# Filter net in edge order as small jobs within LayerNorm and the first attention pass, kept in DRAM

### What does this kernel compute?

```python
# layer 0, for every edge (src, dst): logits = q[src]·k[dst] + two biases,
# softmax over the edges of each dst, agg = segment_sum(v[src] * a), then Wo, LayerNorm, MLP
# layer 1:
xs = x[:, :C] @ (W_in2f_s / sqrt(C));  xv = (x[:, C:] as (n, C, 3)) @ W_in2f_v / sqrt(C)
sj, vj = xs[idx_j], xv[idx_j]                       # one gathered node row per edge
Yv = Y1_SCALE * r_ij / norm(r_ij)
h = softplus(f_ij @ Wf1 + bf1) - log 2              # filter net: f_ij is E x 20, h is E x 128
W = (h @ Wf2 + bf2) * rcut_ij                       # one filter row per edge; 4 x 128 of it are used
m_s = [sj * Y0, (vj . Yv) / sqrt(3)] * W[:, :2F]
m_v = [sj * Yv, vj * Y0] * W[:, 2F:4F]
agg = segment_sum([m_s, m_v], idx_i)                # 8 components of 128 for each node
# then two small projections and a residual
```

### Which lines change?

The filter net is now computed in the order in which edges are stored, before anything of the graph is needed. It is cut into 120 jobs: T transposes the 20 features of 4 x 125 edges, H makes their hidden rows, W makes the 512-wide filter rows of 125 edges. Ten jobs run within the first LayerNorm, 24 after V, and the other 86 are spread over the first pass, four for each of its 22 quads of chunks. Each W job is stored to `w_table` in DRAM (80 x 125 rows of 2 KB). The scattered edge record shrinks from 26 to 6 words and carries the edge's number, by which filter rows are gathered later: 40 chunks ahead of the edge stage, 44 within it. The edge stage runs over the chunks once with whole node rows of 2 KB; ScalarE takes three of the seven products and the first part of the dot product; two of the eight components are kept in SBUF and summed in a second, short pass of TensorE over all chunks. The 20 warming matmuls ahead of the first pass are gone.

```diff
...
+    JOBS = [(kind, g, 0) for g in range(2) for kind in "TH"]
+    for g in range(EG):
+        more = g + 2 < EG
+        JOBS += [("W", g, 0), ("W", g, 1)] + [("T", g + 2, 0)] * more + [("W", g, 2), ("W", g, 3)] + [("H", g + 2, 0)] * more
+    FIRST_JOBS, EARLY_JOBS, QUAD_JOBS = 10, 34, 4
+    WS = 3
+    WR = 40
+    XR = 6
...
+        x_table = dram("x_table", [N, D])
+        w_table = dram("w_table", [EC, EP, FW])
...
+            def store_filters(jobs):
+                for n in jobs:
+                    kind, g, j = JOBS[n]
+                    if kind != "W":
+                        continue
+                    c = w_job(g, j)
+                    sp.wait_ge(S("job_sb"), n + 1)
+                    for a, b in pieces(EP):
+                        sp.dma_start(w_table[c, a:b, :], w_st[c % WS][a:b, :]).then_inc(S(f"st_w{c % WS}"), 16)
+            store_filters(range(FIRST_JOBS))
...
+            store_filters(range(FIRST_JOBS, EARLY_JOBS))
...
+            reload(1)
+            pool.wait_ge(S("ld_slots1"), 16)
+            for b in range(WS):
+                pool.wait_ge(S(f"st_w{b}"), w_stored(b))
+            pool.wait_ge(S("wo_mm"), NT)
+            pool.wait_ge(S("tr_ps"), len(WO_STEPS))
+            pool.wait_ge(S("h0_read"), NT)
+            def filters_in(c):
+                pool.indirect_dma_start(
+                    out=w_buf(c), out_offset=None, in_=w_table[:, :, :].rearrange("c p f -> (c p) f"),
+                    in_offset=bass.IndirectOffsetOnAxis(ap=slots1[:, c, 2:3].bitcast(I32), axis=0)
+                ).then_inc(S(f"w_in{c % WR // 8}"), 16)
+            for c in range(WR):
+                if c == W_LATE:
+                    pool.wait_ge(S("w1_mm"), FT)
+                filters_in(c)
+            pool.wait_ge(S("st_x"), 16 * TILE_PIECES)
+            for c in range(CH):
+                if c >= XR:
+                    pool.wait_ge(S("m_done"), c - XR + 1)
+                pool.indirect_dma_start(
+                    out=xg[:, c % XR, :, :].rearrange("p j f -> p (j f)"), out_offset=None, in_=x_table[:, :],
+                    in_offset=bass.IndirectOffsetOnAxis(ap=slots1[:, c, 1:2].bitcast(I32), axis=0)
+                ).then_inc(S(f"x_in{c % XR // 2}"), 16)
+                if c >= XR and c - XR + WR < CH:
+                    filters_in(c - XR + WR)
...
+            def filter_jobs(jobs):
+                for n in jobs:
+                    kind, g, j = JOBS[n]
+                    last = waiting.pop() if waiting else None
+                    bank = PS[:, 6 + n % 2, :]
+                    act.wait_ge(S("job_ps"), n + 1)
+                    if kind == "T":
+                        act.activation(f20_t[:, g % 2, :], bank[0:4 * NRBF, 0:EP], ACT.Copy).then_inc(S("job_sb"), 1)
+                    elif kind == "H":
+                        if g:
+                            act.wait_ge(S("h_sb"), g)
+                        act.activation(za, bank[:, 0:4 * EP], ACT.Abs, bias=bf1[:, :]).then_inc(S("z_abs"), 1)
+                        act.activation(zr, bank[:, 0:4 * EP], ACT.Relu, bias=bf1[:, :]).then_inc(S("job_sb"), 1)
+                        act.wait_ge(S("z_abs"), g + 1)
+                        act.activation(za, za, ACT.Exp, scale=-1.0).then_inc(S("z_exp"), 1)
+                        waiting.append(g)
+                    else:
+                        c = w_job(g, j)
+                        if c >= WS:
+                            act.wait_ge(S(f"st_w{c % WS}"), 32 * (c // WS))
+                        act.activation(w_st[c % WS][0:EP, :], bank[0:EP, :], ACT.Copy, scale=rcut[:, c:c + 1]
+                                       ).then_inc(S("job_sb"), 1)
+                    if last is not None:
+                        act.wait_ge(S("z_exp"), last + 1)
+                        act.activation(za, za, ACT.Ln, bias=1.0).then_inc(S("z_ln"), 1)
...
+            filter_jobs(range(FIRST_JOBS, EARLY_JOBS))
+            quad_out(0)
+            quad_out(1)
+            for k in range(QUADS0):
+                for half in range(2):
+                    filter_jobs(quad_jobs(k, half))
+                if k < QUADS0 - 3:
+                    quad_out(k + 2)
+                elif k == QUADS0 - 2:
+                    quad_out(k + 1)
+            filter_jobs(LATE_JOBS)
...
+            dot_first(0)
+            for c in range(CH):
+                if c + 1 < CH:
+                    dot_first(c + 1)
+                act.wait_ge(S("t_done"), c + 1)
+                for i in range(3):
+                    ins = act.activation(M[:, c % 3, 2 + i, :], M[:, c % 3, 0, :], ACT.Copy, scale=unit(c, i))
+                ins.then_inc(S("tu_done"), 1)
...
+            def hidden(g):
+                dve.wait_ge(S("z_ln"), g + 1)
+                dve.scalar_tensor_tensor(out=hid[g % 2], in0=za, scalar=-LOG2, in1=zr, op0=ALU.add, op1=ALU.add
+                                         ).then_inc(S("h_sb"), 1)
...
+            hidden_of(range(FIRST_JOBS, (FIRST_JOBS + EARLY_JOBS) // 2))
             slot_data(0)
+            hidden_of(range((FIRST_JOBS + EARLY_JOBS) // 2, EARLY_JOBS))
...
+            for c in range(CH):
+                W = w_buf(c).rearrange("p (b f) -> p b f", b=4)
+                x = xg[:, c % XR, :, :]
+                m = M[:, c % 3, :, :]
+                u = [slots1[:, c, 3 + i:4 + i] for i in range(3)]
+                dve.wait_ge(*x_landed(c))
+                dve.wait_ge(*w_landed(c))
+                if c >= 3:
+                    dve.wait_ge(S("agg1_mm"), c - 2)
+                dve.tensor_tensor(out=m[:, 0:2, :], in0=W[:, 0:2, :], in1=x[:, 0:1, :].to_broadcast([P, 2, C]), op=ALU.mult
+                                  ).then_inc(S("t_done"), 1)
+                dve.wait_ge(S("dot_a"), c + 1)
+                dve.scalar_tensor_tensor(out=m[:, 5, :], in0=x[:, 2, :], scalar=u[1], in1=m[:, 5, :],
+                                         op0=ALU.mult, op1=ALU.add).then_inc(S("dot"), 1)
+                one_hot(c)
+                dve.wait_ge(S("dot"), 2 * c + 1)
+                dve.scalar_tensor_tensor(out=x[:, 0, :], in0=x[:, 3, :], scalar=u[2], in1=m[:, 5, :],
+                                         op0=ALU.mult, op1=ALU.add).then_inc(S("dot"), 1)
+                dve.tensor_tensor(out=vector_kept(c), in0=x[:, 2:4, :], in1=W[:, 3:4, :].to_broadcast([P, 2, C]),
+                                  op=ALU.mult)
+                dve.wait_ge(S("dot"), 2 * c + 2)
+                dve.tensor_tensor(out=m[:, 5:7, :], in0=W[:, 2:4, :], in1=x[:, 0:2, :], op=ALU.mult).then_inc(S("m_done"), 1)
...
+            def job_out(n):
+                kind, g, j = JOBS[n]
+                bank = PS[:, 6 + n % 2, :]
+                if n >= 2:
+                    pe.wait_ge(S("job_sb"), n - 1)
+                if kind == "T":
+                    ins = pe.transpose(bank[0:4 * NRBF, 0:EP], f20[:, 4 * g:4 * g + 4, :].rearrange("p c f -> p (c f)"),
+                                       ident[0:EP, 0:EP])
+                elif kind == "H":
+                    pe.wait_ge(S("job_sb"), JOBS.index(("T", g, 0)) + 1)
+                    for a in range(4):
+                        ins = pe.matmul(bank[:, a * EP:(a + 1) * EP], wf1[:, a, :], f20_t[:, g % 2, :], start=True, stop=True)
+                else:
+                    pe.matmul(bank[0:EP, :], ones_b[:, 0:EP], bf2[:, :], start=True, stop=False)
+                    pe.wait_ge(S("h_sb"), g + 1)
+                    ins = pe.matmul(bank[0:EP, :], hid[g % 2][:, j * EP:(j + 1) * EP], wf2[:, :], start=False, stop=True)
+                ins.then_inc(S("job_ps"), 1)
...
             pe.wait_ge(S("v_rows"), NT)
+            filter_jobs(range(FIRST_JOBS, EARLY_JOBS))
             pe.wait_ge(S("edge_consts"), 1)
             pe.wait_ge(S("pick_done"), 1)
             pe.wait_ge(S("slots_ready"), 1)
-            for n in range(WARM):
-                pe.matmul(PS[:, n % 2, :], ident_b[:, :], pick[:, 0, 0:4, :].rearrange("p h n -> p (h n)"), start=True, stop=True)
             transpose_quad(0)
...
                     spread(2 * k + i, i, k % LR)
+                    filter_jobs(quad_jobs(k, i))
...
-            def filter_rows(g):
-                r = g % 2
-                if g >= 2:
-                    pe.wait_ge(S("ft_sb"), g - 1)
-                for a in range(G4):
-                    ins = pe.transpose(PS[0:NRBF, 4 + r, a * P:(a + 1) * P], slots1[:, g * G4 + a, 6:W1], ident[:, :])
-                ins.then_inc(S("ft_t"), 1)
-            def filter_hidden(g):
-                r = g % 2
-                pe.wait_ge(S("ft_sb"), g + 1)
-                if g >= 2:
-                    pe.wait_ge(S("z_sb"), g - 1)
-                pe.matmul(PS[:, 6 + r, :], wf1[:, :], ft[0:NRBF, r, :], start=True, stop=True).then_inc(S("z_mm"), 1)
...
-            def filters(i, w, half):
-                pr = i * 2 + w + half * 2 * QUADS
-                pe.wait_ge(S("w_sb"), pr + 1)
```

(155 more changed lines are left out.)

350 lines of the change are left out of this document (109 added, 241 removed).

### What does the profiler show before the change?

How to read it: one execution, slowest core, us unless ns; L and a number is a source line. 1 busy time by engine, 2 the same in 40 slices (tenths; PEclk the granted TensorE clock), 3 DMA queues, 4 the chain that set the end, 5 groups by cost and what they waited for, 6 DMA issues and landing times.

```text
span 937.7 us, 10554 instructions
## 1 busy us (share of the span) xinstructions
PE 759.2 (81%) x2994; PEld 440.5 (47%) x2995; DVE 597.1 (64%) x1490; ACT 258.2 (28%) x493; POOL 565.1 (60%) x552
## 2 busy tenths in 40 slices
PE   0199783556669999998992599995899998899996
PEld 0166431333448555545771244443555554455555
DVE  7942623687772888657000144555899996899975
ACT  0025610212110000032120045546344343334432
POOL 5877774777775777778777000000777776677720
PEclk9999887777775999998996699996999999899999
DMA  9712973122255666512311200001322241222221
GB/s 240 129 5 59 328 194 111 27 37 49 49 158 157 195 196 186 146 10 53 90 10 9 104 0 12 1 11 37 96 95 95 92 98 47 93 92 95 94 41 55
DMA packets 56279, 84.31 MB, mean 90 GB/s; under 512 B 33490, under 2 KB 34803, under 8 KB 54737
## 3 DMA queue, kind: packets, MB, share of 16 engines
q0 software_dynamic: 23040, 47.14, 20.1%
q1 hardware_dynamic: 26949, 36.17, 12.8%
q10 hardware_dynamic: 6254, 0.56, 0.5%
HBM read 64.21 MB, written 19.43 MB: 89 GB/s over the span
## 4 chain that ended last, share of the span: by engine, by line
POOL 45%; PE 25%; issue 15%; DVE 7%; DMA 4%; ACT 2%; DVEq 0%; POOLq 0%; SPq 0%; ACTq 0%
POOL slots_dram L458 20%; POOL H L526 16%; POOL logit L499 8%; PE PS L1329 8%; PE PS L1408 7%; PE PS L1381 2%; PE PS L1316 2%; PE PS L1452 1%; DMA H<-x_table,gidx 1%; PE PS L1373 1%; PE PS L1331 1%; DMA BIG<-in_L_gnn_W_dram 1%; DMA slots_dram<-BIG,pos 1%; DVE cmax_all L915 1%; PE PS L1489 1%
## 5 line engine op out<-in xcount | busy, mean ns | idle before, releaser
L526 POOL DMA_INDIRECT H<-x_table,gidx x168 | 185.7, 1106 | 198.3 <-DVE BIG L1052 138.8
L458 POOL DMA_INDIRECT slots_dram<-BIG,pos x160 | 192.4, 1203 | 63.6 <-issue 57.5
L1452 PE MATMUL PS<-HN,O 128*128 128x512 f32 x336 | 160.1, 600 | 8.4 <-DVE HN L1132 8.4
L674 ACT ACTIVATE BIG<-PS,slots 128x256 f32<-128x256 f32 x168 | 70.4, 470 | 147.1 <-PE PS L1443 137.4
L499 POOL DMA_INDIRECT logit<-s_table,gidx x88 | 83.1, 944 | 35.1 <-issue 26.5
L1329 PE MATMUL PS<-ARENA,O 128*128 128x512 f32 x176 | 96.8, 643 | 0.2 <-DVE ARENA L962 0.2
L1452 PEld LDWEIGHTS PS<-HN,O 128*128 128x128 f32 x336 | 63.5, 192 | 57.8 <-issue 53.5
L1443 PE MATMUL PS<-wf,H 128*128 128x256 f32 x336 | 88.6, 386 | 1.3 <-ACT H L668 1.3
L1443 PEld LDWEIGHTS PS<-wf,H 128*128 128x128 f32 x336 | 65.3, 194 | 36.2 <-ACT H L668 25.9
L1408 PE MATMUL PS<-BIG,ARENA 128*128 128x512 f32 x160 | 80.9, 627 | 0.0
L1364 PE MATMUL PS<-BIG 128*128 128x320 f32 x256 | 72.2, 446 | 1.6 <-ACT BIG L625 1.6
(11 more groups left out here) (241 smaller groups left out, 1208.1 us busy)
## 6 DMA issues: line engine op xcount, KB each, us to landing
BIG<-in_L_gnn_W_dram SPq DMA_DIRECT2D x17, 256.0 KB, 2.4
s_table<-ARENA SPq DMA_DIRECT2D x3, 1280.0 KB, 9.6
s_table<-ARENA SPq DMA_DIRECT2D x3, 1220.0 KB, 9.1
H<-x_table,gidx POOLq DMA_INDIRECT x168, 2.8
slots_dram<-BIG,pos POOLq DMA_INDIRECT x160, 2.7
BIG<-in_L_gnn_W_dram SPq DMA_DIRECT2D x5, 512.0 KB, 3.7
BIG<-in_L_gnn_Wqkv_dram SPq DMA_DIRECT2D x4, 512.0 KB, 9.1
logit<-s_table,gidx POOLq DMA_INDIRECT x88, 2.4
```

The source lines that it names most:

```text
L458: pool.indirect_dma_start(out=slots_dram[k][:, :], out_offset=bass.IndirectOffsetOnAxis(ap=pos[:, k, c:c + 1], axis=0), in_=pack[k][:, c, ...
L526: pool.indirect_dma_start(out=xg[:, pr % 4, u, :, :].rearrange("p j f -> p (j f)"), out_offset=None, in_=x_table[half][:, :], in_offset=ba ...
L674: ins = act.activation(wcut[:, w, u, :, :].rearrange("p b f -> p (b f)"), PS[:, 5 + w, u * 4 * HF:(u + 1) * 4 * HF], ACT.Identity, scale=s ...
L1452: ins = pe.matmul(PS[:, ds(tiles[u], 1), :].rearrange("p a n -> p (a n)"), O[:, 2 * w + u, :], M[:, w, u, 1:9, :].rearrange("p m f -> p (m ...
```

### What were the times without the change?

| | before |
|---|---|
| median of 3 runs | 935.74 us (935.5 to 936.45) |
| the profiled execution's own time / its span | 939.46 / 937.7 us |
| PE busy | 759.2 us (81%) |
| DVE busy | 597.1 us (64%) |
| ACT busy | 258.2 us (28%) |
| POOL busy | 565.1 us (60%) |
| chain that ended last, by engine | POOL 45%, PE 25%, issue 15%, DVE 7% |
| mean granted TensorE clock | 0.911 of full speed |

### What was expected?

TensorE was to limit the first pass, and GpSimd's gathers the edge chunks needing two. 936 + 48 (front) - 27 (W2 stage) - 7 (edge stage) = 950 us; predicted 948, range 910 to 980, chance of slower 0.69.

### Did it help?

The kernel now needs 0.96% less time.

The changed kernel takes 927.72 us (median of four) against 936.1 us for the kernel before, measured beside it. The ratio is 0.9904, with a 95% interval of 0.9879 to 0.9928: faster by about 1%. One of the four executions took 1277 us at a mean clock of 0.57; it is left out of the ratio, and the other three lie between 926.05 and 929.08 us. The profiled execution took 929.08 us, its span is 927.3 us (the span runs from the first to the last instruction in the trace).

What follows compares the result with a forecast made beforehand.

Steps and rivals of the forecast that it cites:

- the W2 stage without the filter net: W2 stage: 133 us before, about 100 alone (W2 matmuls 81 us busy); first node-row gather some 27 us earlier.
- The edge stage, forecast 244 us: Edge stage: chunks 195 us, second pass 46, switch 3, sum 244 against 250 before; only 6 to 8 us saved.
- One sum inside the forecast: Edge stage, VectorE per chunk: three 256-wide operations at 0.42 us and three of 0.28, claimed to make about 1.9 us.
- That GpSimd would be the limit where a chunk needs two gathers: Edge stage: GpSimd issues a gather every 1.4 us; 44 chunks need two, 44 x 2.7 = 119 us.
- Added in front, forecast 48 us: Up to the first pass's end: pass starts 20 us later, lasts 28 us longer as TensorE becomes the limit; 48 us.
- the pass before was paced by VectorE: First pass of the kernel before: 123 us, about 4.9 us a quad, claimed to be paced by VectorE (busy 96 us).
- That the delay is passed on in full: After the first pass: V gathers, scatter 1 and the end of the W2 load follow it, passing on all 48 us.
- The way to the other side that was named: Jobs hide in TensorE's idle time, edge stage at VectorE's pace: plus 28, minus 27, minus 35, about 902 us; faster: 0.27.

### Why the prediction had the wrong sign

The forecast was 948 us with 0.69 for slower; the kernel became faster, 927.7 against 936.1 us. That 927.7 lies within the stated range of 910 to 980 is owed to the width of that range: the sum behind it came to plus 14 us, the measured one to minus 10.4.

**The main cause.** Taking the hidden rows of the filter net out of the W2 stage saved 39 us, and what was done to the edge stage saved 16 more; together they are more than the 44 us by which the new jobs delay everything in front. That is shown by the time line of the two traces: the first W2 matmul came at 571.3 us instead of 526.8, from it to the first gather of a node row took 88.3 us instead of 127.5, and the edge stage 242.2 instead of 257.8. For the largest saving it is shown by a run as well: the kernel before, with nothing but those hidden rows left out, took 900.54 us instead of 936, and its W2 stage 88.3 us. For the delay, the changed kernel without the filter jobs of the first pass took 884.6 us, with its first W2 matmul at 530.8. The 16 us of the edge stage were not taken apart by a run of their own: one pass over whole rows, ready filter rows and the work moved to ScalarE stand in them together, less the 48 us that the filter gathers within the stage cost.

**The step that failed: the W2 stage without the filter net.** The forecast took the W2 matmuls at the 81 us that their line showed busy, added 19 for the last tile, and had the first node-row gather 27 us earlier. The stage needed 88.3 us and the gather came 39 us earlier. The mechanism was right, the term was too small by 12. Of these 12, 8 lie in the matmuls: the same 160 are 72.7 us busy in the changed kernel (72.9 with only the hidden rows left out) at nearly the same granted clock (0.97 and 0.96 against 0.96 before). The records of matmuls that follow each other overlap, and where a line is broken up by others the overlap is counted in both: in the mixed stretch up to 638 us the lines of TensorE sum to 122 us while TensorE was busy for 110. The other 4 lie in what surrounds the matmuls: 15.6 us (4 us of other matmuls between them and 11.6 us from the last one to the gather) where the forecast had 19.

**The edge stage, forecast 244 us, took 242.2.** The pieces were about right: the chunks 203 us where 195 had been forecast, the second sum with the switch to it 40 where 49 had been. But the saving was taken as 6 to 8 us and was 15.6, since the stage before was read as 250 us from a window cut at 660 and 910. By its first gather (654.3) and the transposes that end it (912.1) it took 258. An error of 8 us in where a stage begins and ends was as large as the whole term. Neither slip alone turns the sign: with the W2 term right the sum is 938 us, still above 936; with the edge term right as well it is about 929. One sum inside the forecast does not come out: three operations at 0.42 us and three at 0.28 make 2.1 us of VectorE a chunk and not 1.9, and the measured pace was 1.73. It did little harm, since in the first part the chunks go at GpSimd's pace.

**That GpSimd would be the limit where a chunk needs two gathers** was right, and it is the largest thing the change leaves behind. Forecast were 2.7 us for such a chunk; from the start of the first pair (667.5 us) to the end of the last (791.5 us) the 44 took 2.8 us each. With the 44 gathers of filter rows within the stage left out, the kernel took 877.03 us, and all chunks went by in 152 us.

**Added in front, forecast 48 us, measured 44.** The forecast had the first pass (which finds the maximum of each segment) start 20 us later and last 28 us longer. It started 15 us later (184.3 against 169.4) and lasted 28 us longer (134.8 against 106.6). TensorE became its limit, as forecast: it was busy for 127 us of the 136 of the window. What did not hold is that the pass before was paced by VectorE. Its gathers of logits set it: one every 1.25 us makes 5.0 us for four chunks, VectorE waited 20.6 us for gathered logits, and the pass ended 12 us after the last gather had begun. So the two parts are not the prices of the two groups of jobs. With the jobs within the pass left out it still started 14 us later than in the kernel before but lasted only 98.6 us, ended 6 us later, and the first W2 matmul came 4 us later. Of the 44 us, then, 40 are due to the jobs within the pass, which turn a pass limited by gathers into one limited by TensorE, and 4 to all else.

**That the delay is passed on in full** was right. The pass ended 43 us later than in the kernel before. GpSimd waited 40 us for a free buffer for gathered rows of V where it had waited 7 (and 6 with the jobs of the pass left out), its next gather of V began 43 us later, and the first W2 matmul, which needs the last part of W2, 44 us later.

**The way to the other side that was named did not happen.** It had the jobs hide in TensorE's idle time (28 us in front) and the edge stage run at VectorE's pace (35 us saved). The jobs did fall into that idle time in part, and at a higher clock: their matmuls in the pass are 64 + 24 + 14 us, which made it 36 us longer than it is without them, and the clock rose from 0.80 to 0.96. But 44 us were added in front and not 28, and the edge stage ran at VectorE's pace (1.73 us from one gather to the next, from 820.78 to 822.51 us for example) only where one gather was left for a chunk. The kernel became faster by sizes, not by that mechanism.

### What carries over to other kernels?

When work is moved from a late stage to an early one, both terms can be tens of microseconds and the result is their small difference. Measure each stage from its first to its last own instruction, not from a rounded window. Take what remains of it from the times at which its own matmuls start, not from the busy time of their line while other work is mixed in: here the line showed 81 us mixed and 73 us by itself.

Ask of the early stage what paces it now. The first pass here followed a queue of gathers: a start 14 us late became an end 6 us late. It had room for work on the other engines only up to the point where TensorE became its limit, and what they cost beyond that was passed on.

Moving data by gather instead of computing it in place put a price of 1.25 to 1.4 us on GpSimd for each 128 rows. The 40 gathers that ran while GpSimd was idle, beside the W2 matmuls, cost nothing that can be seen: that stage took 88.3 us with them and 88.3 us in the kernel before with the hidden rows left out. The 44 that fell into the edge stage cost 48 us.

### What did the runs show of the hardware?

A gather of 128 rows costs GpSimd at the least the same whatever the size of its rows: the smallest record is 0.94 us for rows of 32 bytes, of 1 KB and of 2 KB alike, and with 0.30 us of issue that is one every 1.25 us. The means in a working stage differ: 1.11 us for the 1 KB rows of the kernel before (DMA share 0.29), 1.13 us for the 2 KB rows in the first part of the changed edge stage (0.63), 0.97 us for the same rows with the filter gathers left out (0.46). They do not follow the DMA share, and what lengthens them was not tried.

The record of a gather is not its landing: rows of 2 KB landed a median of 3.7 us after issue, where the records are about 1.1 us long. The Trainium skill, "Perfetto Trace Analysis", section "DMA Instruction — SWDGE (GPSIMD)", says that the end which the profiler reports for such a DMA is when the last DSP has finished generating descriptors, not when the data has moved. The trace agrees: 1.1 us of record and 3.7 us to landing.

Filler work on TensorE pays a part of itself back through the clock. The 512-column bf16 matmul of the first pass took 493 ns at a granted clock of 0.78 in the kernel before, 478 ns at 0.80 with the jobs of the pass left out, and 391 ns at 0.96 with them. The lines of the kernel before (184 to 279 us) and of the changed one (184 to 320 us):

```profile
L1257 PE MATMUL PS<-ARENA,ident_b 128*128 128x512 bf16 x76 | 37.5, 493 | 16.5 <-DVE cmax_all L915 14.5 <-ACT ARENA L603 1.9
...
L1357 PE MATMUL PS<-ARENA,ident_b 128*128 128x512 bf16 x88 | 34.4, 391 | 3.9 <-ACT ARENA L718 3.9
```

In all, TensorE's busy time in the pass rose from 66 us without those jobs to 127 us with them, while the matmuls of the jobs alone sum to 101 us by their lines.
